# Cross-attention with a clustered FFN: the first four context tiles projected half by half instead of tile by tile

**Profiler page.** The page is one execution under the profiler, slowest core; times in us unless marked ns, Lnnn a source line. Parts: engine busy times, 40 slices in busy tenths (PEclk is TensorE's granted clock), DMA queues, the critical chain, the costliest instruction groups (busy, mean ns, idle before and its releaser), DMA issues.

```text
span 470.5 us, 8546 instructions
## 1 busy us (share of the span) xinstructions
PE 446.2 (95%) x2129; PEld 205.9 (44%) x2129; DVE 397.8 (85%) x842; ACT 284.8 (61%) x690; POOL 254.5 (54%) x326
## 2 busy tenths in 40 slices
PE   4799999999969999999999999999999999997994
PEld 1255555554424444444444444444444444443441
DVE  5976665578987989999999899999989999998686
ACT  2244443366676677777777777767777776774320
POOL 6733333346665666666566666665666666563200
PEclk9999999999979999999999999999999999999998
DMA  7962002004999999999989999888889897676602
GB/s 246 375 183 89 0 1 89 2 0 102 176 178 150 176 173 195 167 176 176 183 175 176 188 173 169 179 178 180 178 172 187 172 175 138 131 128 118 95 1 91
DMA packets 180520, 68.73 MB, mean 146 GB/s; under 512 B 167632, under 2 KB 167760, under 8 KB 180368
## 3 DMA queue, kind: packets, MB, share of 16 engines
q1 hardware_dynamic: 180496, 68.45, 70.8%
HBM read 26.22 MB, written 1.05 MB: 58 GB/s over the span
## 4 chain that ended last, share of the span: by engine, by line
PE 81%; DVE 8%; issue 4%; POOL 3%; ACT 2%; DMA 1%; DVEq 0%; SPq 0%; POOLq 0%
PE o_proj L481 17%; PE pv L464 16%; PE scores L448 15%; PE q_turn L434 7%; PE scores L332 7%; PE q_proj L434 7%; PE o_proj L332 3%; PE pv L332 3%; DVE w_parts L843 2%; PE scores L573 2%; PE q_proj L332 2%; DVE stage L1029 1%; POOL stage L1278 1%; PE scores L338 1%; DMA stage<-in_wk 1%
## 5 line engine op out<-in xcount | busy, mean ns | idle before, releaser
L1278 POOL TENSOR_SCALAR stage<-ring,inv_total 128x512 f16<-128x512 f32 x128 | 96.5, 754 | 118.9 <-DVE inv_total L1016 118.6
L738 ACT ACTIVATE ring<-ring,neg_max 128x512 f32<-128x512 f32 x128 | 92.3, 721 | 79.1 <-DVE neg_max L1023 79.1
L1029 DVE SCALAR_TENSOR_TENSOR stage<-ring,inv_wide,stage 128x512 f16<-128x512 f32 x128 | 125.8, 983 | 2.7 <-POOL stage L1278 2.6
L448 PE MATMUL scores<-kT,qT 128*128 (+1 forms) x384 | 104.3, 381 | 2.0 <-DMA qT<-stage 2.0
L1023 DVE CUSTOM_DVE_ANT_0 ring<-scores,mask 128x512 f32<-128x512 f32 x128 | 87.3, 682 | 20.2 <-PE scores L448 20.1
L464 PE MATMUL pv<-ctx_mem,vals 128*128 128x512 f16 x384 | 95.3, 386 | 1.8 <-DVE stage L843 1.7
L481 PE MATMUL o_proj<-w_parts,stage 128*128 128x512 f16 x384 | 92.3, 379 | 2.9 <-DVE stage L843 1.9
L1223 POOL TENSOR_TENSOR w_parts<-stage,w_parts 128x512 f16<-128x512 f32 (+1 forms) x68 | 79.2, 1166 | 6.0 <-issue 0.9
L464 PEld LDWEIGHTS pv<-ctx_mem,vals 128*128 (+1 forms) x384 | 37.9, 99 | 48.9 <-issue 5.5
L481 PEld LDWEIGHTS o_proj<-w_parts,stage 128*128 128x128 f16 x384 | 37.2, 98 | 49.0 <-DVE stage L843 2.9
L448 PEld LDWEIGHTS scores<-kT,qT 128*128 128x128 f16 x384 | 37.6, 98 | 47.6 <-DMA qT<-stage 2.5
(11 more groups left out here) (106 smaller groups left out, 510.8 us busy)
## 6 DMA issues: line engine op xcount, KB each, us to landing
stage<-in_wq SPq DMA_DIRECT2D x36, 256.0 KB, 3.8
stage<-in_wo SPq DMA_DIRECT2D x32, 256.0 KB, 3.9
stage<-in_wk SPq DMA_DIRECT2D x8, 256.0 KB, 5.8
ctx_mem<-stage SPq DMA_TRANSPOSE x128, 3.2
stage<-in_wv SPq DMA_DIRECT2D x4, 256.0 KB, 5.1
ring<-in_wv SPq DMA_DIRECT2D x4, 256.0 KB, 6.4
acc<-in_x SPq DMA_DIRECT2D x1, 1024.0 KB, 9.4
stage<-in_ctx SPq DMA_DIRECT2D x1, 1024.0 KB, 5.2
```

The costliest lines, as they stand in the source:

```text
L448: last = nc.tensor.matmul(S[h][:], qT[:, tt, a, h * P:(h + 1) * P], kT[:, s, b * TB:(b + 1) * TB, ds(g, 1), :].rearrange("p t o k -> p t ( ...
L738: nc.scalar.activation(ring[:, h], ring[:, h], ACT.Exp, bias=neg_max[:, h:h + 1], scale=-1.0, accum_out=total[:, h:h + 1]).then_inc(exp_re ...
L1029: nc.vector.scalar_tensor_tensor(probs[:, h, LO], ring[:, h], inv_wide[:, h:h + 1], probs[:, h, HI], ALU.mult, ALU.subtract).then_inc(p_lo, 1)
L1278: nc.gpsimd.tensor_scalar(probs[:, h, HI], ring[:, h], inv_total[:, h:h + 1], P_SCALE, ALU.mult, ALU.mult).then_inc(p_hi, 1)
```

**Starting point.**

- Time, median of 3: 471.17 us (471.12 to 472.74)
- Time of the profiled execution: 472.36 us
- Its span in the trace: 470.5 us
- TensorE busy: 446.2 us (95%)
- VectorE, ScalarE, GpSimd busy: 397.8, 284.8, 254.5 us
- Share of TensorE in the chain that ended last: 81%
- First context matmul starts at: 6.70 us
- Tiles 1 to 4 (the loop) run from / to: 24.07 / 70.75 us

**Task.**

```python
def xattn(h, ctx, mask, wq, wk, wv, wo, qw, kw):        # h: layernorm(x)
    q = rmsnorm((h @ wq.T).reshape(B, Q, 32, 128), qw)
    k = rmsnorm((ctx @ wk.T).reshape(B, KV, 8, 128), kw) # rmsnorm over the 128 of a head
    v = (ctx @ wv.T).reshape(B, KV, 8, 128)
    p = softmax(q @ k.T / sqrt(128) + mask)              # 4 query heads share a K/V head
    return (p @ v) @ wo.T
x = x + xattn(layernorm(x), ctx, ...)                    # x (2, 256, 512), ctx (2, 512, 512)
out = x + clustered_ffn(layernorm(x), ...)               # rows and columns selected by cluster hits
```

**Modification.** The first batch's four tiles are projected in the order K half 0 of tiles 0 to 3, V half 0 of tiles 0 to 3, and then K half 1 and V half 1 of each tile. `place(t, half)` gives the position of a projection in that order, from which all semaphore counts and bank numbers follow. K uses all four `scores` banks in turn, and a transpose lands in the bank of the projection that it transposes. The context tiles are loaded directly behind the first K weights, one transfer each. ScalarE casts the first K weights (GpSimd did). The loop over tiles 1 to 4 is written out; x tiles are turned beside the second halves of tiles 0 to 3, and the second batch's context tiles are split in tile 4 (`TB`). `WARM` is 0, so its loop is empty. The core of the diff, in the order SyncE, TensorE, ScalarE, VectorE, GpSimd:

```diff
         S = [bank("scores0"), bank("scores1"), bank("scores2"), bank("scores3")]
-        TR = S[2:4]
...
-        FIRST_CTX = ((0, 1), (1, 2), (2, TB))
+        FIRST_CTX = tuple((k, k + 1) for k in range(TB))
...
+        def place(t, half):
+
+            return TB * half + t if t < TB else HALVES * t + half
...
             load_ctx(0)
             load_weights(stage[:, WK0], wk_d[0], wk_loaded[0])
+            for n in range(1, TB):
+                load_ctx(n)
             sp.dma_start(qk_w[:, 0:1], qw_d).then_inc(norm_w_loaded, 16)
             sp.dma_start(qk_w[:, 1:2], kw_d).then_inc(norm_w_loaded, 16)
             load_weights(stage[:, WV0], wv_d[0], wv_loaded[0])
             load_weights(stage[:, WK1], wk_d[1], wk_loaded[1])
-            load_ctx(1)
             load_weights(ring_block, wv_d[1], wv_loaded[1])
-            load_ctx(2)
             sp.dma_start(acc[:], x_d.rearrange("t p n -> p t n")).then_inc(x_loaded, 16)
             sp.wait_ge(wk_lo[0], C)
...
             def k_proj(t, half):
-                n = HALVES * t + half
-                if past(n, 2):
-                    pe.wait_ge(k_normed, n - 1)
-                project(S[half][:], ctx_cols(t), w_parts[:, wk_sl[half]],
-                        wk_lo[half] if isinstance(t, int) else None).then_inc(k_proj_done, 1)
+                n = place(t, half)
+                if n >= 4:
+                    pe.wait_ge(k_lo, n - 3)
+                project(S[n % 4][:], ctx_cols(t), w_parts[:, wk_sl[half]],
+                        wk_lo[half] if t == 0 else None).then_inc(k_proj_done, 1)
...
-                if past(n, 2):
+                n = place(t, half)
+                if n >= 2:
                     pe.wait_ge(v_lo, n - 1)
-                project(V_BANK[half][:], ctx_cols(t), w_parts[:, wv_sl[half]],
-                        wv_lo[half] if isinstance(t, int) else None).then_inc(v_proj_done, 1)
+                project(V_BANK[n % 2][:], ctx_cols(t), w_parts[:, wv_sl[half]],
+                        wv_lo[half] if t == 0 else None).then_inc(v_proj_done, 1)
...
             def k_turn(t, half):
-                n = HALVES * t + half
+                n = place(t, half)
                 pe.wait_ge(k_normed, n + 1)
-                if past(n, 2):
-                    pe.wait_ge(k_lo, n)
-                turn(TR[half], normed[:, half]).then_inc(kT_done, 1)
+                turn(S[n % 4], normed[:, n % 2]).then_inc(kT_done, 1)
...
             pe.wait_ge(ident_ready, 1)
-            pe.wait_ge(ctx_lo, 1)
-            k_proj(0, 0)
+            for _ in range(WARM):
+                nc.tensor.transpose(QP[:, 0:P], ident[:], ident[:])
+            for t in range(3):
+                pe.wait_ge(ctx_lo, t + 1)
+                k_proj(t, 0)
+            k_turn(0, 0)
+            pe.wait_ge(ctx_lo, TB)
+            k_proj(3, 0)
+            k_turn(1, 0)
             v_proj(0, 0)
-            k_proj(0, 1)
-            k_turn(0, 0)
-            v_proj(0, 1)
+            k_turn(2, 0)
+            v_proj(1, 0)
+            k_turn(3, 0)
+            v_proj(2, 0)
+            v_proj(3, 0)
...
-            def tile_and_x(t):
-                pe.wait_ge(ctx_lo, t + 1)
-                k_proj(t, 0)
-                k_turn(t - 1, 1)
-                v_proj(t, 0)
+            for t in range(TB):
                 k_proj(t, 1)
-                k_turn(t, 0)
-                x_turn(t - 1)
+                if t >= 1:
+                    k_turn(t - 1, 1)
+                    x_turn(t - 1)
                 v_proj(t, 1)
-            with pe.Fori(1, LN_TILES) as t:
-                tile_and_x(t)
+
+            pe.wait_ge(ctx_lo, TB + 1)
+            k_proj(TB, 0)
+            k_turn(TB - 1, 1)
+            x_turn(TB - 1)
+            v_proj(TB, 0)
+            k_proj(TB, 1)
+            k_turn(TB, 0)
+            v_proj(TB, 1)
...
+            def first_high(c):
+
+                act.wait_ge(wk_loaded[0][c], 16)
+                nc.scalar.activation(w_parts[:, wk_sl[0], HI, c], stage[:, WK0, c * N:(c + 1) * N], ACT.Copy,
+                                     scale=W_SCALE).then_inc(wk_hi[0], 1)
+
             act.wait_ge(ctx_loaded[0], 16)
             split_ctx(0, 0)
-            k_square(0, 0)
+            for c in range(C):
+                first_high(c)
             act.wait_ge(ctx_loaded[1], 16)
             split_ctx(1, 1)
-            v_part(0, 0)
-            k_square(0, 1)
+            k_square(0, 0)
+            act.wait_ge(ctx_loaded[2], 16)
+            split_ctx(2, 2)
+            act.wait_ge(ctx_loaded[3], 16)
+            split_ctx(3, 3)
+            k_square(1, 0)
+            k_square(2, 0)
             act.wait_ge(qk_w_ready, 1)
             k_part(0, 0)
-            act.wait_ge(ctx_loaded[2], 16)
-            for k in range(2, TB):
-                split_ctx(k, k)
-            v_part(0, 1)
+            k_square(3, 0)
+            k_part(1, 0)
+            v_part(0, 0)
+            k_part(2, 0)
+            v_part(1, 0)
+            k_part(3, 0)
+            v_part(2, 0)
+            v_part(3, 0)
...
-            for k in range(C):
-                act.wait_ge(wq_loaded[k], 16)
-            def tile_and_x(t):
-                k_square(t, 0)
-                k_part(t - 1, 1)
-                v_part(t, 0)
-                w_scale(WQ_STAGE, t - 1, wq_scaled)
+            for t in range(TB):
                 k_square(t, 1)
-                k_part(t, 0)
-                x_part(t - 1, QTB, xT_done, t)
-                act.wait_ge(ctx1_loaded, 16)
-                split_ctx(t + TB - 1, t - 1)
-                w_high(q_slot[0], WQ_STAGE, t - 1, wq_hi, wq_scaled, t)
+                if t == 0:
+                    for k in range(C):
+                        act.wait_ge(wq_loaded[k], 16)
+                else:
+                    k_part(t - 1, 1)
+                    x_part(t - 1, QTB, xT_done, t)
+                w_scale(WQ_STAGE, t, wq_scaled)
                 v_part(t, 1)
-
-            with act.Fori(1, LN_TILES - 2) as t:
-                tile_and_x(t)
-            for t in range(LN_TILES - 2, LN_TILES):
-                tile_and_x(t)
+                w_high(q_slot[0], WQ_STAGE, t, wq_hi, wq_scaled, t + 1)
+            act.wait_ge(ctx1_loaded, 16)
+            split_ctx(TB, 0)
+            k_square(TB, 0)
+            k_part(TB - 1, 1)
+            x_part(TB - 1, QTB, xT_done, TB)
+            v_part(TB, 0)
+            split_ctx(TB + 1, 1)
+            k_square(TB, 1)
+            k_part(TB, 0)
+            split_ctx(TB + 2, 2)
+            v_part(TB, 1)
+            split_ctx(TB + 3, 3)
...
             ctx_low(0, 0)
             for c in range(C):
                 w_low(wk_sl[0], stage[:, WK0], c, wk_hi[0], wk_lo[0])
-            for c in range(C):
-                w_low(wv_sl[0], stage[:, WV0], c, wv_hi[0], wv_lo[0])
+            ctx_low(1, 1)
+            ctx_low(2, 2)
+            k_sum(0, 0)
+            ctx_low(3, 3)
             dve.wait_ge(norm_w_loaded, 32)
             nc.vector.tensor_tensor(qk_w[:, 2:3], qk_w[:, 0:1], qk_w[:, 1:2], ALU.mult).then_inc(qk_w_step, 1)
             dve.wait_ge(qk_w_step, 1)
             nc.vector.tensor_scalar(qk_w[:, 3:4], qk_w[:, 2:3], -K_SCALE, None, ALU.mult).then_inc(qk_w_ready, 1)
             dve.wait_ge(qk_w_ready, 1)
-            k_sum(0, 0)
-            for c in range(C):
-                w_low(wk_sl[1], stage[:, WK1], c, wk_hi[1], wk_lo[1])
-            ctx_low(1, 1)
             k_norm(0, 0)
+            w_low(wv_sl[0], stage[:, WV0], 0, wv_hi[0], wv_lo[0])
+            k_sum(1, 0)
+            w_low(wv_sl[0], stage[:, WV0], 1, wv_hi[0], wv_lo[0])
+            k_norm(1, 0)
+            w_low(wv_sl[0], stage[:, WV0], 2, wv_hi[0], wv_lo[0])
+            k_sum(2, 0)
+            w_low(wv_sl[0], stage[:, WV0], 3, wv_hi[0], wv_lo[0])
+            k_low(0, 0)
+            k_norm(2, 0)
+            w_low(wk_sl[1], stage[:, WK1], 0, wk_hi[1], wk_lo[1])
+            k_sum(3, 0)
+            k_low(1, 0)
+            k_norm(3, 0)
+            w_low(wk_sl[1], stage[:, WK1], 1, wk_hi[1], wk_lo[1])
             v_low(0, 0)
-            for c in range(C):
-                w_low(wv_sl[1], ring_block, c, wv_hi[1], wv_lo[1])
-            k_sum(0, 1)
-            k_low(0, 0)
-            ctx_low(2, 2)
-            k_norm(0, 1)
-            v_low(0, 1)
-            ctx_low(3, 3)
+            w_low(wk_sl[1], stage[:, WK1], 2, wk_hi[1], wk_lo[1])
+            k_low(2, 0)
+            w_low(wk_sl[1], stage[:, WK1], 3, wk_hi[1], wk_lo[1])
+            v_low(1, 0)
+            k_low(3, 0)
+            w_low(wv_sl[1], ring_block, 0, wv_hi[1], wv_lo[1])
+            w_low(wv_sl[1], ring_block, 1, wv_hi[1], wv_lo[1])
+            v_low(2, 0)
+            w_low(wv_sl[1], ring_block, 2, wv_hi[1], wv_lo[1])
+            w_low(wv_sl[1], ring_block, 3, wv_hi[1], wv_lo[1])
+            v_low(3, 0)
...
-            def tile_and_x(t):
-                tt = t - 1
-                k_sum(t, 0)
```

(116 more changed lines are left out.)

**After the run.** Run time went up by 1.2%.

| | before | after |
|---|---|---|
| Time, median | 471.34 us (471.12 to 472.74, 4 runs) | 476.96 us (475.76 to 479.38, 4 runs) |
| Ratio of the two | | 1.0119, 95% interval 1.0087 to 1.0152 |
| Time / span of the profiled execution | 472.36 / 470.5 us | 479.38 / 477.6 us |
| First projection starts | 6.70 us | 7.78 us |
| Tile 4's first projection starts / its transpose starts | 59.08 / 61.66 us | 64.64 / 68.87 us |

The change made the kernel slower by 5.6 us. The profiled execution is the slowest of the four, so its difference (7.1 us of span) is larger than that of the medians. In the profiles the whole difference is there by 68.87 us: that transpose stands at 61.66 us in the kernel before, 7.2 us earlier. So all of the loss lies ahead of it, and 1.1 us of it is the later first projection (7.78 against 6.70 us).

A forecast was written before the change was run, and what follows sets the result against it. TensorE was taken to bound nearly everything behind the head. From 471.17 us, 3.1 us gained in the head and 2.8 us of new idle time ahead of tile 4 gave about 470.8 us, range 468.6 to 472.8.

The forecast's parts named there:

- gained in the head: Start of the program up to the end of the first halves: new order gains about 3.1 us.
- an earlier first matmul: Program start: the first matmul comes earlier, worth about 0.4 us.
- lost ahead of tile 4: Ahead of tile 4: TensorE waits for the split of a second-batch tile, about 2.8 us idle.
- The sum: Wait ahead of tile 4: 0.60 + about 0.6 + 0.64 us on ScalarE, 0.69 on VectorE, with hand-overs about 2.8 us.
- 3.9 us of idle time in place of 6.6: Up to the end of the first halves: TensorE idles 3.9 us, where it idled 6.6 us before.
- The prediction's own way to the slower side: Head: interleaved K chains and weight parts on VectorE keep idle time about 6.6 us; about 473.6 us; over 0.5% slower: 0.10.

**Why the prediction was wrong.**

The prediction was 0.3 us faster: 3.1 us gained in the head (0.4 us by an earlier first matmul, 2.7 us by less idle time) and 2.8 us lost ahead of tile 4. Measured was 5.6 us slower (476.96 against 471.34 us). The kernel is slower because of the wait ahead of tile 4. The forecast missed by 5.9 us: about 2.3 us because the wait with what follows it cost 5.1 us and not 2.8, and the larger part, about 3.6 us, because the gain in the head did not come.

- **The main cause of the slowdown: the new wait ahead of tile 4, with the slow matmuls behind it.** The second batch's first context tile is now split only behind tile 3's last V part, and TensorE waits for it. In the profile after, the next projection starts 3.5 us late (6.07 us from start to start in place of 2.59), and the matmuls behind the gap take 1.6 us more (4.23 us for a projection in place of 2.59), 5.1 us together. With the split moved a whole tile earlier and nothing else changed, the time was 472.24 us, 0.4 us above the kernel before on the same occasion (ratio 1.0009, 0.9996 to 1.0022). So 5.2 of the 5.6 us went with the wait.
- **The gap was foreseen and mis-sized: 2.8 us of idle TensorE, where the profile has 3.3 us (3.5 us from start to start).** The sum had ScalarE's three operations and VectorE's one. It left out that VectorE's order puts the normalization of the last x tile ahead of that one. This took 1.38 us in place of the 0.54 us before, so VectorE could begin its part only 0.9 us after ScalarE's part was done; with 0.54 us it would have been about 0.1 us.
- **The step that was missing: what an idle TensorE does to its clock.** The prediction priced the gap as idle time alone. Behind it the granted clock was 0.60 for 4.2 us. With the gap filled by 15 dummy matmuls the gap was as long, the clock behind it 1.00 and the projection 2.60 us. How often the changed kernel pays these 1.6 us is open: two of its four executions (475.76 and 476.13 us) have a mean granted clock of 0.989, like the profiled execution of the kernel before, and two have 0.985 and 0.986.
- **The step that failed most, in the head: 3.9 us of idle time in place of 6.6.** From the first matmul to the first K projection of the second half are 8 projections and 4 transposes, 8 x 2.59 + 4 x 0.44 = 22.5 us of work; it took 29.7 us (7.78 to 37.47), so 7.2 us were lost, not 3.9. Of these 2.7 us are the first 36 matmuls, 10.5 us in place of 7.8, as TensorE runs its first matmuls at half rate (0.43 us each until 13.3 us). The kernel before has that too, but partly under its waits for weights. The other 4.5 us are waits for VectorE, 0.6 us more than the whole estimate. The profile records 2.0 us of them as waits for scaled K halves and 1.5 us as waits for low parts of V results; the rest is between the starts and in no recorded wait. The estimate took 0.69 us for each low part of a weight; five of the 16 took 1.0 to 1.1 us. Whether these make up the 0.6 us was not isolated.
- **The half-rate start took 1.7 us of the head's gain.** With the split a whole tile earlier, so that there is no gap, and 24 dummy matmuls ahead of the first data, the time was 470.58 us, 1.7 us below the same kernel without the dummies and 1.2 us below the kernel before. So the new order does gain, but only with a TensorE already at full clock.
- **The prediction's own way to the slower side came true.** It said that the head might keep its idle time of about 6.6 us, for about 473.6 us, and gave a slowdown of over 0.5% a chance of 0.10. The head lost 7.2 us. The reason given, VectorE with K chains and weight parts interleaved, covers 4.5 us of it; the half-rate matmuls are the rest.
- **The first matmul was to come 0.4 us earlier; it came at 7.78 us in place of 6.70 us in the profiles.** In the other kernels with the same head and no dummies it came at 6.68, 6.91 and 6.92 us, so most of this is scatter in the arrival of the first data. ScalarE's cast of the first K weights took 0.63 us where GpSimd's took 1.02 us, but it could begin only at 5.18 us or later (seven profiles of the new order) where GpSimd's began at 4.81 us (one profile of the kernel before). The gain of the faster cast was lost to weights that came later; whether the context tiles now loaded directly behind them are the reason was not tested.
- **What held:** the new order lets TensorE work while weights arrive; the split ahead of tile 4 takes back more than the head could give; and nothing behind it moves: the transpose behind tile 4's first projection is 7.2 us late in the profile, and the end 7.1 us.

The 0.4 us that is left without the wait agrees in direction with the head (53.2 us from the first matmul to tile 4 in that run, 52.4 us before), but its interval includes zero, so this last part is not shown by the times.

**What to carry to other kernels.**

When work is moved out of a pipelined loop, look at the first consumer behind it: what the loop prepared a pass ahead may now be prepared just in time, and that wait is new. Walk the producing engine's whole order up to it, not only the operations that belong to it. Price such a wait on TensorE by its length and by the matmuls that follow it at half rate, here 3.5 + 1.6 us in the profile. And waits in a start-up phase can hide slow first matmuls; an order that removes the waits uncovers them, unless TensorE has been kept busy beforehand. Dummy matmuls for this have to end before the data come: 36 of them ran until about 8.2 us and held the first projection back, 24 ended at 6.6 us and did not.

**What the runs showed of the hardware.**

- An idle TensorE lost its full clock after a wait of 3.3 us (granted clock 0.60 for 4.2 us in one profile, 0.50 for 5.1 us in another of the same gap), and not after a wait of 1.4 us (two profiles). How much is lost differs from one profile to the next.
- The longest single wait does not decide it. Further on, in the kernel before, waits of 1.96 and 1.75 us with three matmuls between them were followed by nine matmuls that took 3.8 us from start to start (136.99 to 140.78). With waits of 1.89 and 1.84 us in the kernel with the split before the last V part, the nine took 1.9 us (139.12 to 141.05). Seven of the eight profiles have the slow ones.
- At the program's start the matmuls of 512 columns were 0.43 us apart although the granted clock was printed as 1.00. There the spacing has to be read, not the clock column.
- VectorE's normalization of an x tile (128x512, float32, two scalars for each row) took 1.38 us in all four instances in the changed kernel and 0.54 us in all four before. The last one ran beside a GpSimd subtraction (62.55 to 63.70 us) that started 0.05 us earlier, and in the kernel before GpSimd's came later. It ended at 63.98 us, 0.28 us after GpSimd's operation. With the split before the last V part the fourth normalization started 0.65 us after GpSimd's subtraction (61.59 and 60.94 us), took 0.78 us, and again ended 0.28 us after it (62.37 and 62.09 us). The Trainium skill, "SBUF — State Buffer", section "Who interferes with whom", says that a VectorE operation in a mode that uses two ports and a GpSimd instruction exclude each other: the one that issues first holds the shared port pair to its end, and the other is blocked. The traces agree with that. That this operation ran in such a mode is not shown, and no run moved GpSimd's subtraction alone.
